# One-core fused layer: weight rounding moved, normalisation split between ScalarE and VectorE, joint roots, and the last tile cut in two

**Profile.** How to read it: one execution, slowest core, us unless ns; L and a number is a source line. 1 busy time by engine, 2 the same in 40 slices (tenths; PEclk the granted TensorE clock), 3 DMA queues, 4 the chain that set the end, 5 groups by cost and what they waited for, 6 DMA issues and landing times.

```text
span 460.4 us, 5764 instructions
## 1 busy us (share of the span) xinstructions
PE 430.1 (93%) x2070; PEld 198.7 (43%) x2078; DVE 247.7 (54%) x396; ACT 220.6 (48%) x402; POOL 176.1 (38%) x216
## 2 busy tenths in 40 slices
PE   1889898799998999899999999999999999999995
PEld 1334354344453444344444444444444444444442
DVE  4779988855849996855345201434540134364126
ACT  5998887643686747761344341023534101353310
POOL 2698899766633436615100090210007212000400
PEclk9999999899999999999999999999999999999999
DMA  8771425002122222023200000230000004000002
GB/s 276 248 275 49 138 65 210 0 3 91 14 79 91 92 93 93 0 91 108 76 1 0 1 0 0 70 114 2 0 0 1 0 29 154 1 0 0 1 0 92
DMA packets 15435, 29.47 MB, mean 64 GB/s; under 512 B 1712, under 2 KB 1712, under 8 KB 15408
## 3 DMA queue, kind: packets, MB, share of 16 engines
q1 hardware_dynamic: 15408, 29.12, 19.3%
HBM read 24.92 MB, written 4.19 MB: 63 GB/s over the span
## 4 chain that ended last, share of the span: by engine, by line
PE 62%; ACT 2%; DVE 1%; issue 1%; DVEq 0%; ACTq 0%
PE ring_b L1111 24%; PE ring_a L1111 21%; PE ring_b L1183 9%; PE ring_b L1182 8%; ACT yy L548 1%; ACT wd L564 1%; ACT wo_hi L535 1%; DVE wd L825 0%; DVE msum L821 0%; DVE yy L969 0%; DVE yy L973 0%; DVE yy L977 0%; PE sums L1095 0%; DVE wu L825 0%; DVE ssqp L734 0%
## 5 line engine op out<-in xcount | busy, mean ns | idle before, releaser
L611 ACT ACTIVATE work<-ring_a,ngs 128x512 f32<-128x512 f32 x48 | 33.0, 687 | 109.5 <-PE ring_a L1111 109.3
L1183 PE MATMUL ring_b<-wd,fu 128*128 128x512 bf16 x192 | 72.8, 379 | 0.4
L1111 PE MATMUL ring_b<-xt_hi,wu 128*128 128x512 f16 x192 | 72.8, 379 | 0.0
L1111 PE MATMUL ring_b<-xt_lo,wu 128*128 128x512 f16 x192 | 72.8, 379 | 0.0
L1111 PE MATMUL ring_a<-xt_lo,wg 128*128 128x512 f16 x192 | 72.8, 379 | 0.0
L1111 PE MATMUL ring_a<-xt_hi,wg 128*128 128x512 f16 x192 | 72.7, 379 | 0.0
L1182 PE MATMUL ring_b<-wd,fu 128*128 128x512 bf16 x184 | 69.7, 379 | 1.5 <-ACT wd L564 1.5
L923 DVE TENSOR_TENSOR fu<-work,fu 128x512 f16<-128x512 f32 x36 | 24.9, 692 | 63.8 <-ACT fu L617 63.8
L958 DVE TENSOR_TENSOR raw<-ring_b,ds_row 128x512 f32<-128x512 f32 x16 | 10.9, 690 | 70.4 <-PE ring_b L1183 70.4
L1111 PE MATMUL ring_b<-fu 128*128 128x512 f16 x192 | 45.7, 389 | 2.7 <-DVE ring_b L860 2.7
L917 DVE SCALAR_TENSOR_TENSOR work<-ring_b,nus,work 128x512 f32<-128x512 f32 x48 | 35.7, 745 | 14.8 <-PE ring_b L1111 14.8
(11 more groups left out here) (131 smaller groups left out, 783.4 us busy)
## 6 DMA issues: line engine op xcount, KB each, us to landing
x_in<-x SPq DMA_DIRECT2D x16, 256.0 KB, 2.8
raw<-x SPq DMA_DIRECT2D x16, 256.0 KB, 2.8
out<-yy SPq DMA_DIRECT2D x16, 256.0 KB, 2.0
raw<-gate_w SPq DMA_DIRECT2D x3, 1024.0 KB, 5.7
raw<-up_w SPq DMA_DIRECT2D x3, 1024.0 KB, 5.7
raw<-down_w SPq DMA_DIRECT2D x3, 1024.0 KB, 5.4
raw<-w_qk_t SPq DMA_DIRECT2D x4, 256.0 KB, 4.6
raw<-w_qk_t SPq DMA_DIRECT2D x1, 1024.0 KB, 7.2
```

Of the source, the lines that this page charges most:

```text
L611: nc.scalar.activation(silu_g[:, n % 2, :], ring_a[a % NA][:, :], ACT.Silu, scale=ngs[:, i:i + 1])\
L1111: last = pe.matmul(dst, lhs, rhs, start=start and n == 0, stop=stop and n == len(terms) - 1)
L1183: last = pe.matmul(dst[:, :], fu_lo[:, i, c:c + P], wd[:, i, :], start=False, stop=(i == IB - 1))
```

**Timings so far.**

| | before |
|---|---|
| time, median of 3 | 462.55 us |
| profiled execution's own time | 462.19 us |
| span of its trace | 460.4 us |
| PE busy | 430.1 us (93%) |
| DVE / ACT / POOL busy | 247.7 / 220.6 / 176.1 us |
| share of the last chain | PE 62%, ACT 2%, DVE 1% |

**Reference program.**

```python
def reference(x, W_in, b_in, W_out, b_out, gate_w, up_w, down_w, gate_scale, up_scale, down_scale):
    # x [2, 1024, 512]; gate_w, up_w [512, 1536]; down_w [1536, 512]; float32
    xn = layernorm(x)                                  # over the last axis, eps 1e-5
    Q, K, V = split(xn @ W_in.T + b_in)
    Q, K = rope(Q), rope(K)                            # rotates the first 256 of 512 features
    A = sum_over_tokens(K / max(norm(K), 1e-12) * V)   # one row of 512 per batch
    s = (A * Q) @ W_out.T + b_out + xn
    q8 = lambda w: w.astype(float8_e4m3fn).astype(float32)
    fuse = silu((xn @ q8(gate_w)) * gate_scale) * ((xn @ q8(up_w)) * up_scale)
    g = silu((fuse @ q8(down_w)) * down_scale)
    return x + s * g
```

**Change tried.** The four blocks of weights rounded in steps 2 to 9 at one per step are rounded in steps 2, 4, 6 and 8, and the next four in steps 12 to 15. For tiles 1 to 5 VectorE writes the normalised x, and ScalarE makes its high half by a copy. GpSimd rotates tile t in step t, without its wait for VectorE's sum of K, and takes the K norm's root of tile t and the layer norm's root of tile t+4 in one `pow`. Column sums of squares of the weights move by a place. ScalarE's order in a step changes; the K weights' first block is converted between the two evacuations of tile 0. In the last chunk GpSimd prepares x + g * (xn + b_out) and the last token tile is computed, combined and stored in two column halves.

```diff
@@ -49,15 +49,16 @@
-ROUND_K = [0] * 2 + [1] * 8 + [0] * 6
+ROUND_K = [0, 0, 1, 0, 1, 0, 1, 0, 1, 0, 0, 0, 1, 1, 1, 1]
 ROUND_POST = [4]
-ROUND_GU = [2, 2, 2, 2, 0, 2, 2, 0, 2, 0, 0, 2]
+ROUND_GU = [2, 0, 2, 2, 2, 2, 2, 0, 2, 0, 2, 0]
 ROUND_Q = [0, 2, 0, 2]
 ROUND_END = [4]
+POST = NT + len(ROUND_POST)
 ROUND = ROUND_K + ROUND_POST + ROUND_GU + ROUND_Q + ROUND_END
-UP_K = [0] + [1] * 8 + [0] * 6 + [1]
-UP_POST = [2, 2, 1, 1]
-UP_GU = [2, 2, 1, 1, 2, 1, 1, 1, 0, 1, 0, 1]
+UP_K = [0, 1, 1, 0, 1, 0, 0, 1, 0, 0, 0, 1, 1, 1, 1, 2]
+UP_POST = [2, 2, 0, 0]
+UP_GU = [1, 1, 2, 2, 2, 2, 0, 2, 0, 2, 0, 0]
 UP_Q = [1] * KC
...
@@ -120,8 +121,10 @@
         mv = sb("mv", [P, NT, 2])
-        veps = sb("veps", [P, NT])
-        rstd = sb("rstd", [P, NT])
+        roots_in = sb("roots_in", [P, 2, NT + TPC])
+        roots = sb("roots", [P, 2, NT + TPC])
+        ksq, veps = roots_in[:, 0, TPC:TPC + NT], roots_in[:, 1, 0:NT]
+        krn, rstd = roots[:, 0, TPC:TPC + NT], roots[:, 1, 0:NT]
         shift = sb("shift", [P, NT])
...
@@ -274,6 +277,15 @@
+        def normal_by_dve(t):
+            return 1 <= t <= 5
+        def wait_normal(eng, t):
+            same = sum(normal_by_dve(n) == normal_by_dve(t) for n in range(t + 1))
+            eng.wait_ge(xn_by_dve if normal_by_dve(t) else xn_by_act, same)
         def wait_xn_low(eng, t):
...
@@ -348,6 +363,12 @@
             def store(t):
+                if t == NT - 1:
+                    for h in range(2):
+                        sp.wait_ge(out_ready, t + h + 1)
+                        cols = half_of(h)
+                        sp.dma_start(out[t * P:(t + 1) * P, cols], yy[:, t % 3, cols]).then_inc(out_stored[t % 3], 16)
+                    return
                 sp.wait_ge(out_ready, t + 1)
...
@@ -372,11 +393,9 @@
             sp.dma_start(wv[:, :, :], w_v.rearrange("(m p) e -> p m e", p=P)).then_inc(wv_landed, 16)
-            for t in range(10, 13):
+            for t in range(10, NT):
                 load_x(t)
             load_piece(("g", 1))
-            for t in range(13, NT):
-                load_x(t)
             load_row(ds_row, down_s, out_rows_landed)
...
@@ -410,19 +429,34 @@
-            def rsqrt_var(t):
+            def add_epsilon(t):
                 pool.wait_ge(stats_ready, t + 1)
-                n = done(pool.tensor_scalar(veps[:, t:t + 1], mv[:, t, 1:2], LN_EPS, 1.0, ALU.add, ALU.mult))
-                pool.wait_ge(pool_done, n)
-                pool.tensor_tensor(rstd[:, t:t + 1], veps[:, t:t + 1], mhalf[:, 0:1], ALU.pow).then_inc(rstd_ready, 1)
+                return done(pool.tensor_scalar(veps[:, t:t + 1], mv[:, t, 1:2], LN_EPS, 1.0, ALU.add, ALU.mult))
+            def shift_of(t):
                 pool.wait_ge(rstd_ready, t + 1)
...
-            def norm_k(t):
+            def rsqrt_var(t):
+                pool.wait_ge(pool_done, add_epsilon(t))
+                pool.tensor_tensor(rstd[:, t:t + 1], veps[:, t:t + 1], mhalf[:, 0:1], ALU.pow).then_inc(rstd_ready, 1)
+                shift_of(t)
+            def norms(t):
+                c = t + TPC
+                if c < NT:
+                    added = add_epsilon(c)
                 pool.wait_ge(ksq_ready, t + 1)
-                n = done(pool.tensor_tensor(krn[:, t:t + 1], ksq[:, t:t + 1], mhalf[:, 0:1], ALU.pow))
-                pool.wait_ge(pool_done, n)
+                if c < NT:
+                    pool.wait_ge(pool_done, added)
+                    pool.tensor_tensor(roots[:, :, c], roots_in[:, :, c], mhalf[:, :], ALU.pow).then_inc(rstd_ready, 1)
+                    shift_of(c)
+                else:
+                    pool.tensor_tensor(krn[:, t:t + 1], ksq[:, t:t + 1], mhalf[:, 0:1], ALU.pow)\
+                        .then_inc(rstd_ready, 1)
+                    pool.wait_ge(rstd_ready, c + 1)
                 pool.tensor_scalar(krn[:, t:t + 1], krn[:, t:t + 1], 1e12, KHAT_UP, ALU.min, ALU.mult)\
...
@@ -432,7 +466,6 @@
                     pool.wait_ge(k_rotated, 2 * t)
-                    pool.wait_ge(k_added, t)
                 pool.wait_ge(k_ready, t + 1)
...
@@ -473,6 +506,15 @@
+            def gated_residual(t):
+                pool.wait_ge(xb_ready, t + 1)
+                pool.wait_ge(g_ready, t + 1)
+                n = done(pool.tensor_tensor(xb[:, t % TPC, :], xb[:, t % TPC, :], gg[:, t % TPC, :], ALU.mult))
+                pool.wait_ge(pool_done, n)
+                pool.tensor_tensor(xb[:, t % TPC, :], xb[:, t % TPC, :], xf[:, t % TPC, :], ALU.add)\
+                    .then_inc(xbg_ready, 1)
             def finish(t):
...
@@ -488,12 +530,8 @@
             for t in range(NT):
-                if t:
-                    rotate_k(t - 1)
-                if t + TPC < NT:
-                    rsqrt_var(t + TPC)
-                norm_k(t)
-            rotate_k(NT - 1)
+                rotate_k(t)
+                norms(t)
             rotate_q(0)
...
@@ -506,27 +544,36 @@
                         finish(t)
+                else:
+                    for t in range(j * TPC, (j + 1) * TPC):
+                        gated_residual(t)
...
             def xn_high(t):
+                if t >= NX:
+                    act.wait_ge(gram_full, KC * (t - NX + 1))
+                if normal_by_dve(t):
+                    wait_normal(act, t)
+                    nc.scalar.activation(xn_hl[:, t % NX, 0, :], x_in[:, t % TPC, :], ACT.Copy)\
+                        .then_inc(xn_hi_ready, 1)
+                    return
                 act.wait_ge(shift_ready, t + 1)
                 act.wait_ge(stats_ready, t + 1)
-                if t >= NX:
-                    act.wait_ge(gram_full, KC * (t - NX + 1))
                 nc.scalar.activation(xn_hl[:, t % NX, 0, :], x_in[:, t % TPC, :], ACT.Identity,
                                      bias=shift[:, t:t + 1], scale=rstd[:, t:t + 1]).then_inc(xn_hi_ready, 1)
-            def normalise(t):
                 act.wait_ge(xn_hi_ready, t + 1)
                 nc.scalar.activation(x_in[:, t % TPC, :], x_in[:, t % TPC, :], ACT.Identity,
-                                     bias=shift[:, t:t + 1], scale=rstd[:, t:t + 1]).then_inc(xn_ready, 1)
-            def evacuate_turned(t):
+                                     bias=shift[:, t:t + 1], scale=rstd[:, t:t + 1]).then_inc(xn_by_act, 1)
+            def evacuate_turned(t, h0=0, h1=2):
                 act.wait_ge(turned, t + 1)
                 j, c = t // TPC, (t % TPC) * P
-                nc.scalar.activation(xt_hi[:, j, :, c:c + P], turn[:, 0, :, :], ACT.Copy)
-                nc.scalar.activation(xt_lo[:, j, :, c:c + P], turn[:, 1, :, :], ACT.Copy).then_inc(xt_ready, 1)
+                for h in range(h0, h1):
+                    xt = xt_hi if h == 0 else xt_lo
+                    last = nc.scalar.activation(xt[:, j, :, c:c + P], turn[:, h, :, :], ACT.Copy)
+                if h1 == 2:
+                    last.then_inc(xt_ready, 1)
...
@@ -552,7 +599,7 @@
                 act.wait_ge(scale_ready, SPLIT.index(kind) + 1)
-                act.wait_ge(split_squares_ready, {"k": 2, "q": 6, "o": 10}[kind])
+                act.wait_ge(split_squares_ready, {"k": 1, "q": 5, "o": 9}[kind])
                 for k in range(k0, k1):
...
@@ -644,25 +691,22 @@
             xn_high(0)
-            normalise(0)
-            sum_squares("k", 2)
-            evacuate_turned(0)
-            weight_high("k")
+            evacuate_turned(0, 0, 1)
+            weight_high("k", 0, 1)
+            evacuate_turned(0, 1, 2)
+            weight_high("k", 1, KC)
             xn_high(1)
-            normalise(1)
             xn_high(2)
-            normalise(2)
             evacuate_turned(1)
...
                     xn_high(t + LAG)
-                    normalise(t + LAG)
+                scale_up(blocks_of(UP, t))
                 square_k(t)
+                if t:
+                    k_high(t - 1)
                 if t + 2 < NT:
                     evacuate_turned(t + 2)
-                if t:
-                    k_high(t - 1)
-                scale_up(blocks_of(UP, t))
                 if 3 <= t < 3 + KC:
...
@@ -710,9 +754,15 @@
+            def normalise(t):
+                dve.wait_ge(rstd_ready, t + 1)
+                dve.wait_ge(stats_ready, t + 1)
+                dve.tensor_scalar(x_in[:, t % TPC, :], x_in[:, t % TPC, :], mv[:, t, 0:1], rstd[:, t:t + 1],
+                                  ALU.subtract, ALU.mult).then_inc(xn_by_dve, 1)
             def xn_low(t):
                 dve.wait_ge(xn_hi_ready, t + 1)
-                dve.wait_ge(xn_ready, t + 1)
+                wait_normal(dve, t)
                 dve.tensor_tensor(xn_hl[:, t % NX, 1, :], x_in[:, t % TPC, :], xn_hl[:, t % NX, 0, :], ALU.subtract)\
...
@@ -935,10 +985,10 @@
                             ffn_scale(1)
-                        quantise(blocks_of(ROUND, NT + 1 + i))
-                        if i == 1:
+                        quantise(blocks_of(ROUND, POST + i))
+                        if i == 2:
```

(97 more changed lines are left out.)

**After the run.** Change in run time: +0.8%.

The changed kernel took 466.15 us (median of 4 runs, 464.64 to 466.51) against 462.2 us (461.54 to 462.75): ratio 1.008, 95% interval 1.0058 to 1.0103. It is slower by 3.95 us, where 9 us less was forecast. One run of 1184.9 us, of a kernel further down whose other seven took 464.43 to 466.17 us, was in a slow state and enters no ratio.

What follows compares the result with a forecast made beforehand. The prediction took TensorE, busy 430 of 460 us, to bound the kernel. Its gains, 0.8 (start) + 4 (K steps) + 2 (first gram) + 0.8 (column sums) + 1.4 (tail) = 9.0 us, gave 453.5 us, range 450.0 to 458.5.

Steps and rivals of the forecast that it cites:

- K steps: K stage: GpSimd's work falls to 4.9 us a step, under TensorE's 5.7, giving back 4 us of TensorE's idle time.
- start term: Kernel start: less ScalarE and VectorE work before the first K matmul, and an earlier scale, gain about 0.8 us.
- strongest way to slower: K stage: a loop of K's taking, squaring and GpSimd's work sets the step at 6.45 us; 472 us, chance of slower 0.06.
- Column sums: Moved column sums of the weights: worth about 0.8 us of gain.
- The first gram's stop: Stop at 78 to 84 us, the wait for the first gram: earlier VectorE takes perhaps 2 us off.
- tail: After the last product: one operation of 0.69 us goes and two work on half a tile, gaining 1.4 us.

**Why the prediction was wrong.**

**The outcome.** The change made the kernel 3.95 us slower (466.15 against 462.2 us), and 453.5 us was forecast, with 450.0 to 458.5 as the range. The main cause is two reorderings that came with the change, not the work that it moved between engines. ScalarE's scale-up of the weight blocks was put ahead of its square of K and its evacuation of the transposes; with that alone put back the kernel took 461.51 us. The rounding and the column sums of the first chunk's gate and up pairs got a new schedule; with that alone put back it took 462.47 us. With both put back it took 457.98 us, 8.17 us less than the changed kernel and 4.45 us less than the 462.43 us of before in the same runs (ratio 0.9902, interval 0.9885 to 0.9919). What is left of the change is a gain.

**K steps: the failed step.** The forecast said that GpSimd's 4.9 us in a step, under TensorE's 5.7, would let TensorE set the step, and gave back 4 us of TensorE's idle time in these steps. It compared each engine's sum of work. None of these sums set the step: ScalarE, VectorE and GpSimd take turns in fixed order, and the round through them is longer than any one's work. In the changed kernel VectorE's low half of K began at 26.33 and 32.99 us, a round of 6.66 us. In that round VectorE normalised x, then ScalarE made its high half, scaled up a weight block (1.1 us), squared K and made K's high half, and only then VectorE could go on. In this step TensorE has not 5.7 but 3.2 us of work, since the first gram product comes only after this stop, so it stopped for 3.46 us. With the scale-up put back behind the transposes the round of ScalarE that had taken 6.65 us took 5.48, the stop was 2.29 us and the first gate product came at 126.4 us, not 132.6.

With 2 us more for the first gram, 6 us were to be won up to the first gate product. Instead that stage took 3.7 us more (120.4 against 116.7 us from the first K product). Most of that is clock: TensorE's waits grew only from 9.9 to 11.1 us, while the lower clock cost up to 5.1 us (0.66 of full from 30 to 40 us, after the stop of 3.46, is 3.4 of them) where it had cost 1.7. The forecast's 4 us were also too many for what there was: of the 5.2 us of idle time that it counted from 10 to 30 us, 2.7 are the wait before the first K product, which its start term had already priced.

**The rivals in the K stage.** With ScalarE normalising all tiles again the time was 465.51 us, 0.64 less than as changed, so VectorE's normalisation is not the main cause; the round through GpSimd, 6.29 and 6.70 us from one layer norm shift to the next, takes its place. With GpSimd's joint root of the K norm and the layer norm taken apart it was 463.72 us, 2.43 less. The trace shows the later stops shrink (from 2.15 us to two of 0.53 and 0.45, and from 1.77 to 1.12 us), so the joint root may have a share there; its size is not settled, as the ratios to before, 1.0043 (1.0013 to 1.0073) and 1.008 (1.0058 to 1.0103), overlap, and the second power in a step filled GpSimd to 9.19 of 10 us. The forecast's strongest way to slower was near this: it named the round through the square of K and GpSimd at 6.45 us a step and 472 us in all, with a chance of 0.06. It was the right kind of mechanism with the wrong parts. Without a scale-up that round measured 5.41 us, as half of the rotation runs before the square; with one, which the forecast left out, 6.58 us. And it took every step to be hit; the scale-up comes in 9 of 16.

**Column sums: wrong in sign.** The forecast gave the moved column sums of the weights 0.8 us of gain and put the new order of rounding around them at nothing. The stretch from the first gate product to the first down product took 57.4 us instead of 54.8, 2.6 more: 0.9 us more idle time before the two column sums (2.22 and 0.54 us, against 1.39 and 0.47) and 1.7 us of lower clock behind the first (0.96 of full from 140 to 150 us, 0.87 from 150 to 160). The schedule rounds two blocks behind each of five pairs in a row, where VectorE has up to 5.6 us of work beside 3.45 us of TensorE's, and puts the sum that TensorE waits for behind them. Moving that one sum a pair earlier made it worse, 469.0 us: the next wait grew from 0.54 to 5.64 us. The old schedule, rounding and sums together, gave 54.8 us again; how much of it is the rounding's and how much the sums' was not taken apart.

**The first gram's stop: right in kind, too small.** TensorE waited 2.7 us for VectorE to take the first gram, up to 83.6 us, and then had a clock of 0.72 from 84 to 90 us, 1.7 us of loss. In the changed kernel both are gone, where the forecast took 2 us off. What this gave, the new stops took.

**Start and tail: right, sizes slightly off.** Start: 0.6 us (first K product at 12.21 instead of 12.81), forecast 0.8; in the traces of the six kernels built from the changed one it came at 11.96 to 12.57 us, so there is a gain, but one trace does not settle its size. Tail: 1.8 us (15.8 to 14.0 us from the last down product to the end), forecast 1.4; the last tile's two operations took 0.48 and 0.42 us in place of three of 0.75, 0.69 and 0.69.

**What stays open.** With both orders put back, TensorE still stops for 1.2 to 2.3 us in each of four early K steps, 6.3 us in all up to 40 us; before the change its waits up to 42 us were 0.62, 1.84 and 0.99 us. ScalarE's round of 5.48 us against 3.2 us of TensorE's work fits these stops. Whether VectorE's normalisation, the joint root, or the rotation of K in the tile's own step makes it that long is not shown: undoing them together with the two orders was not tried, and the earlier rotation, whose second half waits for ScalarE's square (1.76 us at 65.7 us in the changed kernel), was never put back.

**What to carry to other kernels.**

Before work is moved between engines that run in fixed order, follow the round of waits through them and add up one turn of it; busy sums below the step's length promise nothing. The step to compare it with can differ from stage to stage: here TensorE had 3.2 us of work in the first steps and 5.7 later. Filler work, such as preparing weights, belongs behind the operations that another engine waits for. Filler that fills an engine leaves no slack for a small sum that TensorE needs: spread the filler, as moving the sum alone cost 2.85 us more. When a stage is sped up, look at the next one: in the trace with the scale-up put back, 6.2 us were won in the K stage and 3.4 lost again to a schedule that had no slack.

**What was not expected of the hardware.**

VectorE's rounding of 1024 columns with two inputs from on-chip memory took 1.23 us alone and 2.00 us where it began inside a GpSimd subtraction, four times of five in one stretch; its fusing operation, with one input from the accumulators, took 0.75 us at 143.17 us in the changed kernel, inside a subtraction from 142.79 to 143.95 us. The Trainium skill, GPSIMD Engine Reference, section Specifications, states that GpSimd shares its memory interfaces with VectorE and that they contend when VectorE's instruction has two such inputs; the trace agrees, 0.77 us more for each. One of these stands in the stop of 2.22 us, before the sum that TensorE waits for.

A stop of the same length did not always cost the clock. After 2.22 us of idle time at 147 to 149 us the clock granted to the changed kernel was 0.87 from 150 to 160 us, which is time at the lower of its two levels, 1.2 instead of 2.4 GHz. With the scale-up behind the transposes a stop of 2.22 us, ending at 142.75 us, left the window from 140 to 150 us at 1.00. The closest pair is the stop at 65 to 67 us in two kernels with the same K stage: after 2.15 us the clock was 0.86 from 60 to 70 us in the changed kernel, after 2.16 us it was 1.00 with the old schedule of the pairs put back. And 2.29 us of idle time in the early K steps cost clock in the kernel with only the scale-up put back (0.83 from 30 to 40 us) but none in the one with both orders put back (1.00):

```profile
30.00:40.00 10.00, 8.23 (x43) 3.90 (x44) 8.20 (x13) 7.20 (x16) 8.52 (x13) 0.83 0.45 160
```
